# Moving a residual ahead of the maxima, and one product behind the last scores, in a two-layer adaLN transformer kernel

## The chip, the cores and the metric

The kernel runs on one core of one Trainium2 chip. The metric is device time in microseconds (us) for one launch, the median of several runs; lower is better.

## The reference

The model has two layers over eight sequences of 256 tokens with 256 channels. Each layer normalizes, scales and shifts its input by a conditioning vector, attends, adds the result through a gate, normalizes again, goes through a feed forward, and adds that through a second gate. Cut to what matters here:

```python
# layer 0
h = layernorm(x) * (1 + ca) + sa
x = x + ga * attention(h, Wq, Wk, Wv, Wo)      # 32 query heads, 8 key/value heads of width 8, rope, causal
h = layernorm(x) * (1 + cb) + sb
hidden = fwht(silu(h @ W1.T) * (h @ W3.T))     # 1024 wide, Walsh-Hadamard transform
x = x + gb * (hidden @ W2.T)                   # the residual that is moved
# layer 1
x = x + ga1 * attention1(modulated x)          # 16 query heads on one key/value head
x = x + gb1 * moe(modulated x)                 # 16 experts, 6 per token, and a shared expert
```

## The kernel before

Every engine's instruction stream is written out by hand, in the order in which the engine runs it, and semaphores tie the streams together. The part that matters is layer 0, which goes through eight turns, one for each sequence (`layer0_turns`). Turn `ia` does three things side by side: the layer 0 attention of sequence `ia` (`b`), the layer 0 feed forward of sequence `ia - 1` (`jf`), and pieces of layer 1 for sequences `ia - 2` and `ia - 3` (`c1` and `c2`). The last three down products of sequence `ia - 2` (`prev`), and the residual that closes its feed forward, also lie in turn `ia`.

A turn has three stretches.

- **The start.** TensorE (PE) projects queries, finishes the down products of `prev` (L1646), transposes the normalized rows, and makes the first gate and up product `gu0(jf, 0)` (L1587). VectorE (DVE) rotates queries and keys, and splits them into a high and a low part (`low_qk`, L1200, the last of them for its second block).
- **The maxima.** PE makes six groups of scores, `scores(0)` to `scores(5)` (masks at L1829, products at L1834 and L1837), into four PSUM banks. DVE reduces each group to row maxima, `maxima(n)` (L1237), four reductions a group, and frees the banks for the next group. Between the groups, lists written by hand say what else each engine does: `PE0_MAX` for PE (gate and up products "gu", down products "down"), `DVE0` for the feed forward tiles on DVE (`tile`, L1212 and L1213). The down product 0 of `jf`, behind `scores(2)`, starts to write PSUM bank `FO`, which still holds the finished feed forward of `prev`; it waits until `residual0(prev)` has read it (semaphore `ffn0_read`).
- **The contexts.** Eight groups `g` of transposed scores: PE makes a wide product of 1024 columns into the banks `SPA` (L1902, two instructions) and one of 512 into `SPB` (L1907), ScalarE (ACT) takes the exponential (L944, L949), GpSimd (POOL) masks (L717), PE multiplies by the values (`pv`, L1886 and L1889), and DVE copies the result out (L1311). The banks of `SPA` and `SPB` are those of the maxima, so the first wide product waits for the last maxima. `PE0_CTX` lists what PE does between `SPA` and `SPB` of a group. In group 1, PE also makes the product that ranks tokens for the experts of layer 1 (`rank`, L1748 to L1751), which waits for DVE's expert selection (`r_counts`, L1396); in group 2 it transposes the layer 1 input (L1574), and in group 3 it makes keys and values for layer 1 (L1693).

The residual has two halves. The first multiplies `FO` by the gate into `rope_tmp` (L1126) and stands behind `maxima(1)` and `tile(1)`. The second adds `rope_tmp` to the residual stream (L1131) and stands behind `tile(4)`, after all maxima. The second half raises `x_done`. SyncE (SP) waits for it before it loads the next gate row over the one in use, and layer 1's `mean` for the same sequence waits for it on DVE.

A turn number counts from 0. Turns 2 to 7 have a `prev`; turns 1 to 7 have a `jf`, and so a product `gu0(jf, 5)`.

Of the kernel before, what the change touches and what calls it, by code (L numbers as in the profile page):

```python
# [138 lines left out]
def wait(eng, sem, b, per, n):  # L139

    v = b * per + n
    if v > 0:
        eng.wait_ge(sem, v)
# [47 lines left out]
def adaln_two_layers(nc, x, consts, routeb, routef, padrows, cT, wmod, wq, wk, wv, wo, w13, w2, wk1, wv1, bcol1, wo1,  # L191
                     bo1, gate, moe, gate_rows, hs, xs, acc, out):
    ctx = ExitStack()
    with ctx:
# [255 lines left out]
        def chains(t):  # L450


            return (t - 2 if t >= 2 else None), (t - 3 if t >= 3 else None)

        def before(jf):

            return None if not jf else jf - 1
# [2 lines left out]

        PE0_MAX = {0: [("gu", 1)], 1: [("gu", 2)], 2: [("down", 0), ("gu", 3)], 3: [("down", 1)], 4: [("gu", 4)]}
        PE0_CTX = {0: [("down", 2)], 1: [("gu", 5)], 2: [("down", 3)], 3: [("down", 4)], 4: [("gu", 6)]}
        DVE0 = {0: 0, 1: 1, 2: 2, 3: 3}
        DVE0_CTX = {0: 5, 3: 6}
        ACT0_CTX = {1: [("high", 4), ("tanh", 5)], 2: [("high", 5)], 4: [("tanh", 6)], 5: [("high", 6)]}
# [596 lines left out]
        def _(dve):  # L1064
# [55 lines left out]
            def ffn_residual(layer, b, Y, used, per, read, half):  # L1120

                m = L[layer]["ffn"]
                if half != 1:
                    wait(dve, s[used], b, per, per)
                    wait(dve, m["gate_in"], b, 16, 16)
                    dve.tensor_tensor(Y, FO.rearrange("p (t d) -> p t d", t=TT),  # L1126
                                      spread(GB_[1][:, :].rearrange("p (a d) -> p a d", a=1), 1, TT), ALU.mult)\
                        .then_inc(s[read], 1)
                if half != 0:
                    wait(dve, s[read], b, 1, 1)  # L1130
                    dve.tensor_tensor(xboth(b), xboth(b), Y, ALU.add).then_inc(m["x_done"], 1)  # L1131
# [65 lines left out]
            def low_qk(b, c):  # L1197
                rows = P if c < 2 else 64
                wait(dve, s["qk_high"], b, 3, {2: 1, 0: 2, 1: 3}[c])
                dve.tensor_tensor(QL[0:rows, c, :], QR[0:rows, c, :], QH[0:rows, c, :].bitcast(F32),  # L1200
                                  ALU.subtract).then_inc(s["qk_split"], 1)
# [6 lines left out]
            def hidden0(b, j):  # L1208

                wait(dve, s["tanh"], b, HT, j + 1)  # L1210
                hid = HB[slot(j, HT)[0]][:, :]
                order(dve, dve.scalar_tensor_tensor(hid, hid, 1.0, GUP[j % 2][:, 0:T], ALU.add, ALU.mult))  # L1212
                dve.tensor_tensor(hid, hid, GUP[j % 2][:, T:2 * T], ALU.mult).then_inc(s["hid"], 1)  # L1213

            def residual0(b, half=None):
                ffn_residual(0, b, RT[:, :, :], "down_used", HT, "ffn0_read", half)

            def turn0(ia, jf, nxt):
                b, prev = ia, before(jf)
                c1, c2 = chains(ia)  # L1220

                def part(what, c):
                    if c is not None:
                        chain(what, c)

                def tile(j):
                    if jf is not None:
                        hidden0(jf, j)

                def maxima(n):  # L1230


                    c, u = n // 3, n % 3
                    for gg in range(4):
                        wait(dve, s["s_ps"], b, 3 * KV, 4 * n + gg + 1)
                        to = NM[:, 0, c, gg, :] if u == 0 else NM[:, 1, c, gg, 2 * u - 2:2 * u]
                        dve.tensor_reduce(to, B_MAX[gg].rearrange("p (r t) -> p r t", r=REP if u == 0 else 2),  # L1237
                                          AX.X, ALU.max, negate=True).then_inc(s["max_done"], 1)

                def split_maxima(c):  # L1240
                    wait(dve, s["max_done"], b, 3 * KV, 12 * c + 12)
                    wait(dve, s["nmT_ps"], b, 2, c)
                    nm = NM[:, :, c, :, :]
                    order(dve, dve.tensor_copy(NMS[:, :, c, 0, :, :], nm))
                    dve.tensor_tensor(NMS[:, :, c, 1, :, :], nm, NMS[:, :, c, 0, :, :].bitcast(F32), ALU.subtract)\
                        .then_inc(s["nm_split"], 1)

                if jf is not None:
                    mean(0, "ffn", jf)
                rotate(b, 0)  # L1250
                if jf is not None:
                    norm(0, "ffn", jf, XN[1])
                low_qk(b, 0)
                rotate(b, 1)
                if jf is not None:
                    low_hT(0, jf)
                low_qk(b, 1)
                if b == 0:
                    gates(0)
                for n in range(6):  # L1260
                    maxima(n)
                    if b == 0:

                        if n < 3:
                            mod_rows(1, n)
                        if n == 3:
                            mod_cols(1)
                            gates(1)
                    if n == 0:
                        part("mean2", c2)  # L1270
                    if n == 1:
                        part("norm2", c2)
                    if n == 2:
                        split_maxima(0)
                    if n == 4:
                        part("max2", c2)
                    if n == 5:
                        split_maxima(1)
                    if n in DVE0:
                        tile(DVE0[n])  # L1280
                    if n == 1 and prev is not None:
                        residual0(prev, 0)
                if b == 0:
                    dve.wait_ge(w2_split, 2)
                tile(4)
                if prev is not None:
                    residual0(prev, 1)
                part("mean", c1)
                part("route", c2)
                part("route2", c2)  # L1290

                def contexts(n):

                    tt, q = n % 2, n // 2
                    wait(dve, s["oT_ps"], b, 4, n + 1)
                    v = B_OT[n].rearrange("p (g r e) -> p g r e", g=4, r=REP)
                    rd = RD[:, tt, 4 * q:4 * q + 4, :]
                    order(dve, dve.reciprocal(rd, v[:, :, :, DH]))
                    for g in range(4):
                        ins = dve.tensor_tensor(  # L1300
                            CX[:, tt, (4 * q + g) * 32:(4 * q + g + 1) * 32].rearrange("p (r d) -> p r d", r=REP),
                            v[:, g, :, 0:DH],
                            spread(rd[:, g, :].rearrange("p (r o) -> p r o", o=1), 2, DH), ALU.mult)
                    ins.then_inc(s["ctx_done"], 1)

                for g in range(KV):
                    if g == KV - 1:
                        contexts(0)
                        contexts(1)
                    wait(dve, s["pv_ps"], b, KV, g + 1)  # L1310
                    dve.tensor_copy(OS[:, g, :], CTX[:, 0:T]).then_inc(s["o_done"], 1)  # L1311
                    if g == 0:
                        part("norm", c1)
                        part("place", c2)
                    if g in DVE0_CTX:
                        tile(DVE0_CTX[g])
                    if g == 1 and nxt is not None:
                        if nxt == 1:
                            dve.wait_ge(ld_rest, 112)
                        mean(0, "attn", nxt)  # L1320
                    if g == 4:
                        part("max", c1)
                    if g == 5 and nxt is not None:
                        norm(0, "attn", nxt, XN[0])
                    if g == 5:
                        part("softmax", c1)
                contexts(2)
                contexts(3)
                part("wo", c1)
                tile(7)  # L1330
                if nxt is not None:
                    if prev is not None:
                        wait(dve, L[0]["ffn"]["x_done"], prev, 1, 1)
                    start0(nxt)
                part("wo_add", c1)
                residual(b)
# [198 lines left out]
            for q in range(-2, NSH + NT):  # L1535
# [11 lines left out]
                n = late_at(q)  # L1547
# [17 lines left out]
        def _(pe):  # L1565
# [190 lines left out]
            def turn0(ia, jf, nxt):  # L1756
# [101 lines left out]
                for n in range(6):  # L1858
# [3 lines left out]
                    if n == 1:  # L1862
                        q_stack(3)
                    parts(PE0_MAX, n)
                    if b == 0:
# [28 lines left out]
                for g in range(KV):  # L1894
# [9 lines left out]
                    ins.then_inc(s["st_ps"], 1)  # L1904
                    parts(PE0_CTX, g)
                    wait(pe, s["exp_done"], b, 2 * KV, 2 * g)
# [244 lines left out]
```

## Time and profile before

| what | value |
|---|---|
| time, median of 3 runs | 1130.54 us (1122.22 to 1133.53) |
| time of the profiled execution | 1124.66 us |
| its span, first to last instruction | 1122.9 us |
| mean granted TensorE clock | 0.881 of full speed |
| PE, DVE, ACT, POOL busy | 84%, 63%, 41%, 41% of the span |

The profiled execution lies 5.88 us below the median. The granted clock has two levels, 1.0 (2.4 GHz) and 0.5 (1.2 GHz). A busy PE is not PE at its peak, since its matmuls overlap and their ends are modelled. The eight turns of layer 0 take the first 672 us or so of the span; the rest is the tail of layer 1 and its experts.

### The profile page before, as it was taken

What the parts mean: (1) busy time and instruction counts of PE and PEld (TensorE: products, weight loads), DVE (VectorE), ACT (ScalarE), POOL (GpSimd) and SP (SyncE); (2) the same over time, 40 slices, a digit from 0 to 9 for tenths busy, and PEclk for the clock granted to TensorE, in tenths of its full rate; (3) what the DMA queues carried; (4) which work ended last, traced back from release to release, by engine and by line L of the source; (5) the groups of instructions that cost most, each with busy time, mean ns of one, the idle gap of its engine ahead of it and who ended that gap; (6) DMA issues with size and microseconds to landing.
All of it is one profiled execution on the core that took longest, in us unless ns stands there. A gap on an engine that the chain in (4) does not pass through costs nothing. (4 is left out here: it accounts for less than half of the span.)

```text
span 1122.9 us, 21170 instructions
## 1 busy us (share of the span) xinstructions
PE 942.5 (84%) x6577; PEld 749.7 (67%) x6577; DVE 710.4 (63%) x2200; ACT 460.0 (41%) x1120; POOL 455.9 (41%) x479
## 2 busy tenths in 40 slices
PE   1579969899899889889889988686969999999960
PEld 0435746658658657657657668586968999999950
DVE  0671645746736756757748745488838777777747
ACT  0314324263343352353352434254527555555530
POOL 0133014150351561451352444453217676666750
PEclk9866979989869789789789898698979999999985
DMA  9981752705500010100100101652266777777768
GB/s 365 315 262 47 228 165 86 259 12 188 174 23 17 35 52 6 53 32 11 48 33 16 43 32 59 223 208 90 91 195 124 128 125 128 126 129 127 127 102 263
DMA packets 73049, 133.33 MB, mean 119 GB/s; under 512 B 8144, under 2 KB 63312, under 8 KB 71520
## 3 DMA queue, kind: packets, MB, share of 16 engines
q0 software_dynamic: 20736, 28.85, 14.8%
q1 hardware_dynamic: 42528, 50.69, 14.5%
q10 hardware_dynamic: 9680, 52.45, 13.8%
q8 instruction: 59, 0.97, 0.4%
q14 instruction: 46, 0.38, 0.1%
HBM read 96.27 MB, written 77.64 MB: 155 GB/s over the span
## 5 line engine op out<-in xcount | busy, mean ns | idle before, releaser
L761 POOL DMA_INDIRECT ffn_sums<-tile_y,tile_index x112 | 176.4, 1575 | 116.6 <-ACT tile_y L1003 52.0
L1982 PE MATMUL psum<-moe_weights,hT_ffn_high 128*128 (+1 forms) x576 | 135.8, 359 | 14.6 <-DVE hT_ffn_low L1532 14.6
L1237 DVE TENSOR_REDUCE minus_max<-psum 128x2 f32<-128x512 f32 (+1 forms) x192 | 119.1, 683 | 36.1 <-PE psum L1834 28.8
L658 POOL TENSOR_TENSOR hid_low<-hid,hid_high 128x256 fp32r<-128x256 f32 x64 | 46.8, 731 | 197.8 <-ACT hid_high L814 197.8
L687 POOL DMA_INDIRECT expert_rows<-token_rows,places x96 | 99.4, 1036 | 49.8 <-DVE places L1420 25.5
L717 POOL TENSOR_SCALAR_AFFINE_SELECT probs<-probs 128x512 f32<-128x512 f32 x128 | 82.0, 654 | 91.9 <-ACT probs L944 68.6
L1982 PEld LDWEIGHTS psum<-moe_weights,hT_ffn_high 128*128 128x128 f32 x576 | 94.6, 197 | 20.6 <-issue 11.8
L1982 PE MATMUL psum<-moe_weights,hid_high 88*128 (+1 forms) x576 | 106.2, 307 | 0.0
L944 ACT ACTIVATE probs<-psum 128x1024 f32<-128x1024 f32 x64 | 65.6, 1025 | 80.0 <-PE psum L1902 79.9
L1311 DVE COPY ctx_raw<-psum 128x256 f32<-128x256 f32 x64 | 27.1, 423 | 110.5 <-PE psum L1889 110.2
L980 ACT ACTIVATE hid<-psum 128x176 f32<-128x176 f32 x144 | 45.8, 318 | 93.4 <-PE psum L1982 93.1
L1982 PEld LDWEIGHTS psum<-moe_weights,hid_high 88*128 88x128 f32 x576 | 79.8, 196 | 0.6 <-issue 0.5
L1902 PE MATMUL psum<-q_stack,k_stack 26*128 26x512 f32 x128 | 55.5, 518 | 29.0 <-DVE minus_max L1237 14.5
L1532 DVE TENSOR_TENSOR hT_ffn_low<-psum,hT_ffn_high 128x256 fp32r<-128x256 f32 x128 | 54.2, 423 | 39.6 <-ACT hT_ffn_high L1011 39.4
L1343 DVE SCALAR_TENSOR_TENSOR hid<-hid,psum 128x176 f32<-128x176 f32 x144 | 48.3, 335 | 46.9 <-ACT hid L980 46.5
L1982 PE MATMUL psum<-moe_weights,hT_ffn_low 128*128 (+1 forms) x288 | 71.5, 330 | 0.0
L1587 PE MATMUL psum<-hT_ffn_high,w_high 128*128 128x256 f32 x256 | 62.1, 328 | 5.0 <-ACT hT_ffn_high L801 2.7
L2041 PE MATMUL psum<-ident,tile_rows 128*128 128x128 f32 x256 | 52.9, 289 | 14.5 <-DMA tile_rows<-expert_rows 9.2
L988 ACT ACTIVATE hid_high<-psum 88x256 fp32r<-88x256 f32 x144 | 54.8, 381 | 12.3 <-PE psum L2013 11.8
L1003 ACT ACTIVATE tile_y<-psum 128x256 f32<-128x256 f32 x112 | 43.1, 385 | 38.0 <-PE psum L1982 38.0
L1982 PE MATMUL psum<-moe_weights,hid_low 88*128 (+1 forms) x288 | 58.6, 286 | 0.0
L1011 ACT ACTIVATE hT_ffn_high<-psum 128x256 fp32r<-128x256 f32 x128 | 48.7, 381 | 23.6 <-PE psum L2041 13.4
(264 smaller groups left out, 2263.9 us busy)
## 6 DMA issues: line engine op xcount, KB each, us to landing
expert_rows<-in_padrows ACTq DMA_DIRECT2D x8, 4608.0 KB, 24.8
tile_rows<-expert_rows SPq DMA_DIRECT2D x112, 144.0 KB
acc_rows<-ffn_sums SPq DMA_DIRECT2D x24, 256.0 KB, 6.3
ffn_sums<-in_padrows ACTq DMA_DIRECT2D x2, 2048.0 KB, 36.1
moe_raw<-in_moe ACTq DMA_DIRECT2D x3, 1216.0 KB, 11.9
moe_raw<-in_moe ACTq DMA_DIRECT2D x2, 1824.0 KB, 14.0
setup_area<-in_wmod SPq DMA_DIRECT2D x2, 1536.0 KB, 12.8
moe_raw<-in_moe ACTq DMA_DIRECT2D x1, 2432.0 KB, 26.0
```

The source lines that it names most:

```text
L687: po.indirect_dma_start(xs[:, :], bass.IndirectOffsetOnAxis(ap=IDX[par][:, tt, k:k + 1], axis=0), HR[:, par, tt, :], None).then_inc(sent[p ...
L717: po.affine_select(out=pr, in_=pr, compare_op=ALU.is_ge, fill=0.0, base=0, pattern=[[0, REP], [1, P]], channel_multiplier=-1).then_inc(s[" ...
L761: po.indirect_dma_start(acc[i % SUMS][:, :], bass.IndirectOffsetOnAxis(ap=IX[:, i:i + 1], axis=0), YS[:, i % 4, :], None, compute_op=ALU.a ...
L944: nc.scalar.activation(PR[g % 2][:, 0:4 * T], SPA, ACT.Exp, scale=SC0).then_inc(s["exp_done"], 1)
L988: nc.scalar.activation(HH[q % 3][0:HK, :], BK[h_bank(q)][0:HK, 0:T], ACT.Copy, scale=0.5 if q < NSH else 1.0).then_inc(s["high"], 1)
L1011: nc.scalar.activation(HFH[:, u % 2, :], BK[a_bank(u)][:, 0:D], ACT.Copy).then_inc(s["x_high"], 1)
L1237: dve.tensor_reduce(to, B_MAX[gg].rearrange("p (r t) -> p r t", r=REP if u == 0 else 2), AX.X, ALU.max, negate=True).then_inc(s["max_done" ...
L1532: dve.tensor_tensor(HFL[:, u % 2, :], BK[a_bank(u)][:, 0:D], HFH[:, u % 2, :].bitcast(F32), ALU.subtract)\
L1587: ins = mm(out, w[wi], m[mi], start=first, stop=last)
L1902: ins = mm(SPA[:, i * 512:(i + 1) * 512], KST[R, c, 0:P], QST[R, c, 2 * i:2 * i + 2, :], start=True, stop=True)
L1982: ins = mm(out, x(k, xs_), w(k, ws), start=(first and n == 0), stop=(last and n == 5), skip_group_check=True)
L2041: ins = nc.tensor.transpose(BK[a_bank(u)][:, k * P:(k + 1) * P], XT[:, u % 4, k * P:(k + 1) * P], ident)
```

## The change

The two halves of `residual0(prev)` are joined and put right behind `low_qk(b, 1)`, ahead of `maxima(0)`. On PE, `gu0(jf, 5)` leaves group 1 of the contexts, where it stood between `SPA` and `SPB`, and goes behind `scores(5)`, ahead of the transposes of the layer 1 rows (`row`, L1738). Nothing else moves, and no wait is written anew: the residual still waits for all eight down products of `prev` and for its gate row, and `gu0(jf, 5)` still waits for tile 3.

```diff
-        PE0_MAX = {0: [("gu", 1)], 1: [("gu", 2)], 2: [("down", 0), ("gu", 3)], 3: [("down", 1)], 4: [("gu", 4)]}
-        PE0_CTX = {0: [("down", 2)], 1: [("gu", 5)], 2: [("down", 3)], 3: [("down", 4)], 4: [("gu", 6)]}
+        PE0_MAX = {0: [("gu", 1)], 1: [("gu", 2)], 2: [("down", 0), ("gu", 3)], 3: [("down", 1)], 4: [("gu", 4)], 5: [("gu", 5)]}
+        PE0_CTX = {0: [("down", 2)], 2: [("down", 3)], 3: [("down", 4)], 4: [("gu", 6)]}
...
                 low_qk(b, 1)
+                if prev is not None:
+                    residual0(prev)
                 if b == 0:
                     gates(0)
                 for n in range(6):
...
                     if n in DVE0:
                         tile(DVE0[n])
-                    if n == 1 and prev is not None:
-                        residual0(prev, 0)
                 if b == 0:
                     dve.wait_ge(w2_split, 2)
                 tile(4)
-                if prev is not None:
-                    residual0(prev, 1)
```

## Rows read from the trace of the kernel before

**Rows 1.** The page, busy time of each engine.

```profile
PE 942.5 (84%) x6577; PEld 749.7 (67%) x6577; DVE 710.4 (63%) x2200; ACT 460.0 (41%) x1120; POOL 455.9 (41%) x479
```

**Rows 2.** Windows, PE, turns 3 and 4: stretch, length, busy (count), clock, DMA share, GB/s.

```profile
265.82:351.00 85.18, 78.01 (x529) 0.82 0.38 123
351.00:432.17 81.17, 73.13 (x528) 0.87 0.09 32
```

**Rows 3.** Timeline, DVE, turn 4: start, us, instruction, count, idle before and releaser.

```profile
359.70 0.42 DVE L1200 TENSOR_TENSOR qk_low<-qk_rot,qk_high 128x256 fp32r<-128x256 f32 x1
362.56 2.48 DVE L1237 TENSOR_REDUCE minus_max<-psum 128x4 f32<-128x512 f32 x4 [2.44 <-PE psum L1834]
...
370.49 0.68 DVE L1126 TENSOR_TENSOR rope_tmp<-psum,gate_b_ffn 128x512 f32<-128x512 f32 x1
371.09 2.48 DVE L1237 TENSOR_REDUCE minus_max<-psum 128x2 f32<-128x512 f32 x4
...
377.13 0.69 DVE L1237 TENSOR_REDUCE minus_max<-psum 128x4 f32<-128x512 f32 x1 [2.34 <-PE psum L1834]
```

**Rows 4.** Timeline, PE, turn 4, the down product behind the third group of scores.

```profile
371.32 0.36 PE L1646 MATMUL psum<-w_hadamard_high,hid_high 128*128 128x256 f32 x1 [1.40 <-DVE rope_tmp L1126]
```

**Rows 5.** Tile `rope_tmp`, who waited for it: us and times.

```profile
  PE psum L1646: 7.8, 6
```

**Rows 6.** Timeline, PE, turn 4, from the last scores to the fifth context group.

```profile
383.71 0.66 PE L1738 MATMUL psum<-ident,hT 128*128 128x128 f32 x4
386.25 1.21 PE L1902 MATMUL psum<-q_stack,k_stack 26*128 26x512 f32 x2 [1.88 <-DVE minus_max L1237]
...
391.38 0.80 PE L1587 MATMUL psum<-hT_ffn_high,w_high 128*128 128x256 f32 x2
...
394.24 0.79 PE L1907 MATMUL psum<-q_stack,k_stack 26*128 26x512 f32 x1
...
396.17 0.73 PE L1902 MATMUL psum<-q_stack,k_stack 26*128 26x512 f32 x2
...
404.24 0.73 PE L1902 MATMUL psum<-q_stack,k_stack 26*128 26x512 f32 x2
```

**Rows 7.** Timeline, PE, turn 3, the same stretch.

```profile
301.05 0.73 PE L1902 MATMUL psum<-q_stack,k_stack 26*128 26x512 f32 x2 [1.88 <-DVE minus_max L1237]
...
304.52 0.80 PE L1587 MATMUL psum<-hT_ffn_high,w_high 128*128 128x256 f32 x2
...
309.77 1.22 PE L1902 MATMUL psum<-q_stack,k_stack 26*128 26x512 f32 x2
...
320.59 2.08 PE L1693 MATMUL psum<-hT,wk 128*128 128x256 f32 x4
...
324.06 0.73 PE L1902 MATMUL psum<-q_stack,k_stack 26*128 26x512 f32 x2
```

**Rows 8.** Timeline, DVE, turn 3, the residual's second half and the expert selection.

```profile
304.30 0.84 DVE L1131 TENSOR_TENSOR residual<-residual,rope_tmp 128x512 f32<-128x512 f32 x1
...
308.19 0.17 DVE L1396 TENSOR_TENSOR r_counts<-r_counts,r_selected_both 128x16 bf16<-128x16 bf16 x1
```

**Rows 9.** Windows, PE, stretches of one granted clock in turns 3 and 4, columns as in Rows 2.

```profile
303.30:323.70 20.40, 20.40 (x99) 0.50 0.09 28
...
371.60:374.90 3.30, 3.30 (x18) 0.50 0.20 66
...
385.20:395.40 10.20, 9.15 (x32) 0.50 0.14 47
395.50:415.90 20.40, 18.23 (x165) 1.00 0.10 34
```

**Rows 10.** Timeline, PE, first wide product of turn 1; first and third of turn 7.

```profile
156.96 1.19 PE L1902 MATMUL psum<-q_stack,k_stack 26*128 26x512 f32 x2 [7.70 <-issue]
...
629.38 0.72 PE L1902 MATMUL psum<-q_stack,k_stack 26*128 26x512 f32 x2 [1.88 <-DVE minus_max L1237]
...
638.33 0.73 PE L1902 MATMUL psum<-q_stack,k_stack 26*128 26x512 f32 x2
```

## The prediction

> **What bounds the kernel now.** PE is busy most of all engines, 84% of the span [rows 1], but that share mixes stages; what counts is who waits for whom inside a turn. I read, in this order, the windows by turn, DVE's and PE's timelines of turn 4, the list of who waits for the residual's tile, and the granted clock by stretch. Turn 4 lasts 81.17 us [rows 2]; turns 5 and 6 repeat it, and their rows are not shown. In the maxima DVE sets the pace: it runs back to back from the first reductions at 362.56 until it waits 2.34 us ahead of the fourth group at 377.13 [rows 3]. That wait starts on PE: down product 0 sat 1.40 us idle for the residual's multiplication [rows 4], 7.8 us over the six turns [rows 5]. After the last maxima PE again sat idle, 1.88 us, until DVE freed the banks [rows 6]. In the contexts PE, ACT and DVE hand work to each other, and the clock decides: in turn 3 it stood at half for 20.4 us, in turn 4 for 10.2 us, and then at full for 20.4 us [rows 9]. Turn 3 is 4.01 us longer than turn 4 [rows 2].
>
> **The residual, new place.** Between the last split, which ends at 360.12 (359.70 + 0.42), and the first reductions DVE waits 2.44 us for PE [rows 3]. The residual costs 0.68 + 0.84 us [rows 3, 8], with gaps some 1.6 us, and fits; 0.8 us of cover is left. Its wait for the down products is past: PE issues the last of them ahead of the stack products, the first gate and up product and the scores that DVE waits for. Queued behind it on DVE are only those reductions. Without the cover the price is 6 x 1.6 = 9.6 us. On SP the earlier `x_done` releases the next gate row, but that load stands in SP's order behind the row copies that need the last maxima, so it starts no earlier for it; nothing else in the step issues a DMA, and POOL's queue is not passed.
>
> **The residual, old place.** Down product 0 starts 1.40 us sooner. In turn 4 the clock fell to half at about 371.6, just after that gap, for 3.3 us [rows 9], and what PE did there would take half of it, 1.65 us less. From PE the fourth group can then start at 377.13 - 1.40 - 1.65 = 374.1. DVE itself was ready at 377.13 - 2.34 = 374.8 and has 0.6 us less to do (371.09 - 370.49) [rows 3], so 374.2. The later of the two gives 2.9 us; I take 2.8. In turns 3 to 6 the same stretch is at half clock; in turns 2 and 7 it is at full, and only the wait goes, 7.8 / 6 = 1.3 us. Sum: 4 x 2.8 + 2 x 1.3 = 13.8 us. The next groups are bound by DVE and hand this on to the first wide product. What is late next there is that product itself, still behind the last reduction.
>
> **Product 5, new place.** In group 1 it takes 2.86 us at half clock (391.38 to 394.24) [rows 6], so 1.43 at full. The gap ahead of the first wide product is 1.88 us [rows 6], so it fits with 0.4 left if the clock is full there, and makes that product 1.0 us late if it is half. ACT's row copy behind the delayed transposes still lies ahead of its first exponential. In turn 1 the gap is 7.70 us [rows 10].
>
> **Product 5, old place.** Without it `SPB` of group 1 starts up to 2.86 us sooner. What ends last next is `rank`, which waits for DVE's selection. In turn 3 the selection ends at 308.36, 7.31 us after the first wide product at 301.05 [rows 7, 8]; the residual's second half (0.84) no longer lies ahead of it, so 6.45, and with `rank` itself the third wide product comes some 6.7 us after the first. Now it comes 8.72 us after it in turn 3 [rows 7], 9.92 in turns 4 to 6 [rows 6], 8.95 in turn 7 [rows 10]. That gives 2.0 + 3 x 3.2 + 2.2 us. Turns 1 and 2 have no `rank`; there I take the product's own 2.8 us each (bounds 1.43 and 2.86, its two durations). Sum: 19.4 us. Both parts together would be 33 us, if the clock did as now.
>
> **What that does to the clock.** It won't, I think. Rows 9 and 6 show that in turn 4 the clock came back at about 395.4, just after product 5 had run dense for 2.86 us; turns 5 to 7 do the same. In turn 3 the same product ran from 304.52 on, inside the low stretch, and the clock stayed at half, though PE was busy for all of the 20.4 us [rows 7, 9], until the layer 1 key and value products that begin at 320.59. The wide scores, the value products and one down product of groups 1 to 3, which ran meanwhile, did not bring it back. After the change no gate and up product is left between the first wide product and those of group 3, and the wait for `rank` opens gaps of a few tenths to 1 us in group 1. Falls followed gaps of 1.40 and 1.88 us [rows 4, 6, 7]. I expect half clock from group 1 to group 3 in every turn, as in turn 3. Its price: from the third to the fifth wide product 8.07 us at full clock [rows 6], 14.29 at half [rows 7], so 6.2 us a turn. Turn 3 pays this already. Turns 4 to 7: 24.9 us. Turns 1 and 2 have less layer 1 work there; between 0 and 6.2 I take 5 each, nearer to the turn that shows it: 10. Against it, turn 3 needs 26.94 us from the fifth wide product to its end, turn 4 27.93 [rows 2, 6, 7]: 1.0 us back in four turns, 4 us. Together +31 us.
>
> The Trainium skill (TensorE: Matmul & The Clock Gate, "Why this matters for your kernels") has it that full clock is lost only by a long idle gap between bursts. The trace disagrees: gaps of under 2 us went ahead of the falls above, and turn 3 stayed at half while PE was never idle. By that rule the clock would hold after the change, which is the first rival.
>
> **Sum.** 1124.66 - 13.8 - 19.4 + 31 = 1122.5; I say 1122. The median of the runs is 5.9 us higher than the profiled run. A few more turns like turn 3, at 4.0 us each, would explain that, and the change makes all turns alike in this, so I add nothing.
>
> **The rivals.**
> - *The clock holds.* Then nothing of the 31 us is paid, and turn 3 also loses its own 6.2: 1124.66 - 33.2 - 6.2 = 1085; if it comes back halfway, in group 2, some 1104. For it: the wide gap ahead of the contexts is filled with dense work. Against it: turn 3, and that group 1 keeps less of PE's work than now. Chance 0.2.
> - *Slower: half clock already ahead of the contexts.* The new product 5 then costs 2.86 us in a 1.88 us gap, 1.0 us a turn, and group 0 runs at half as in turn 4 and not as in turn 3: third wide product 9.92 against 8.72 us after the first, 1.2 us more. Over seven turns 15.4 us: 1138, 1.2% above the profiled run of before. It decides if the clock falls before product 5 ends; in turn 4 it fell at 385.2, inside the gap that the product now fills. Chance 0.15.
> - *The residual is not covered:* scores of the first group come sooner than I think, or the reductions wait for the residual: 1122 + 9.6 = 1132. Chance 0.05.
>
> **How the numbers follow.** My forecast has 0.6, with a range of its own of 1113 to 1132: the unknown 0 to 6.2 us of turns 1 and 2, and one or two turns that regain the clock 3 us early. The 80% range goes from 1099 to 1138: it leaves out most of the first rival and the upper half of the second. A measurement of this kernel tells about 1% (11 us) from no change, since three runs already spread by 11.3 us. Faster than 1119.2: all of the first rival and a third of mine, 0.39. Slower than 1141.8: part of the second rival and the tail of mine, 0.13. Within 1%: 0.48.
>
> **What would show it.** `rope_tmp` keeps no one waiting any more, and L1131 runs ahead of the first maxima; the fourth group of maxima comes some 23.3 us after the turn's first query product, not 26.1 (377.13 - 351.00); L1587 appears between the last scores and the first wide product; the third wide product comes 6.7 us after the first. The step that I trust least is the clock: if the windows from the third to the fifth wide product show 1.0, the first rival holds, and if a window ahead of the first wide product shows 0.5, the second.

## The result, and the profile after

| | before | after |
|---|---|---|
| median of 16 runs each | 1130.40 us (1122.22 to 1133.63) | 1137.55 us (1130.04 to 1143.90) |
| ratio, 95% interval | | 1.0070 [1.0048, 1.0092] |
| profiled execution, span | 1124.66, 1122.9 | 1135.33, 1133.6 |
| mean granted clock | 0.881 | 0.869 |

The change makes the kernel 0.7% slower; 1122 us, a small gain, was forecast. Ratios here take a kernel's undisturbed runs alone, which leaves out three of the six runs of product 5 alone and one run each of the narrow filler and of product 6 in group 1.

In the kernel after, lines behind the edit stand two lines higher (L1902 is L1900, L1587 is L1585, L1646 is L1644, L1396 is L1394). Turn 4 starts at 349.36. First DVE's timeline, which answers to [rows 3]:

```profile
358.39 0.68 DVE L1126 TENSOR_TENSOR rope_tmp<-psum,gate_b_ffn 128x512 f32<-128x512 f32 x1
359.11 0.69 DVE L1131 TENSOR_TENSOR residual<-residual,rope_tmp 128x512 f32<-128x512 f32 x1
360.89 2.48 DVE L1237 TENSOR_REDUCE minus_max<-psum 128x4 f32<-128x512 f32 x4 [1.09 <-PE psum L1832]
...
372.57 2.48 DVE L1237 TENSOR_REDUCE minus_max<-psum 128x4 f32<-128x512 f32 x4
...
387.80 0.53 DVE L1393 TENSOR_TENSOR r_selected_both<-r_selected 128x16 bf16<-128x16 bf16 x1
388.37 0.66 DVE L1394 TENSOR_TENSOR r_counts<-r_counts,r_selected_both 128x16 bf16<-128x16 bf16 x1
```

Both halves of the residual are over at 359.80, and DVE still waits 1.09 us for the first scores: the new place is covered. The fourth group of maxima starts 23.21 us into the turn and waits for nobody; before, it came after 26.1 us with a wait of 2.34 [rows 3]. Who waits for the residual's tile now (that view's list). The six waits of PE of [rows 5] are gone. ACT's line belongs to the rotation, which writes the same tile; the last line is the wait for the very last residual, behind layer 0, which stood at 4.3 us before:

```profile
who waited for it (us, times):
  ACT qk_high L835: 44.0, 9
  PEld psum L2039: 4.2, 1
```

PE's timeline of turn 4, for [rows 6]:

```profile
379.05 0.51 PE L1585 MATMUL psum<-hT_ffn_high,w_high 128*128 128x256 f32 x2
...
381.68 0.73 PE L1900 MATMUL psum<-q_stack,k_stack 26*128 26x512 f32 x2 [0.54 <-DVE minus_max L1237]
...
385.88 0.87 PE L1884 MATMUL psum<-probs,v_aug 128*32 128x256 f32 x8 [0.73 <-POOL probs L717]
...
389.17 0.17 PE L1746 MATMUL psum<-r_selected,rank_rows 128*128 128x16 bf16 x1 [1.99 <-DVE r_counts L1394]
...
389.38 1.22 PE L1900 MATMUL psum<-q_stack,k_stack 26*128 26x512 f32 x2
...
403.60 0.73 PE L1900 MATMUL psum<-q_stack,k_stack 26*128 26x512 f32 x2
```

Product 5 fills the old gap, and the first wide product waits 0.54 us instead of 1.88. It comes 32.32 us into the turn, not 35.25. But the third comes 7.70 us after it, with PE idle for 1.99 us ahead of `rank`, and the fifth another 14.22 us later; before, that took 8.07 [rows 6]. The windows say why (columns as in [rows 2]; the first row is turn 4, the second its low stretch, the last three the low stretches of turns 1 and 7):

```profile
349.36:430.24 80.88, 74.21 (x528) 0.85 0.09 32
...
386.20:403.20 17.00, 15.01 (x82) 0.50 0.10 33
...
154.10:174.50 20.40, 16.69 (x80) 0.50 0.13 49
181.40:188.20 6.80, 6.80 (x47) 0.50 0.01 2
659.20:666.00 6.80, 6.43 (x47) 0.50 0.19 67
```

From group 1 to group 3 of turn 4 the clock stands at half, as forecast. This turn gains 2.9 us ahead of the first wide product and 2.2 behind it, and pays 6.2 for the clock.

### The profile page after: what moved, and what is told of

The parts are those of the page before. It is cut to its first block and busy times, and to the rows that moved or that the text cites. A ratio compares the mean times of both kernels' runs of the same rounds, so it can differ in the third digit from the quotient of the medians.

```text
span 1133.6 us, 21170 instructions
## 1 busy us (share of the span) xinstructions
PE 951.0 (84%) x6577; PEld 751.8 (66%) x6577; DVE 712.5 (63%) x2200; ACT 458.1 (40%) x1120; POOL 453.9 (40%) x479
## 5 line engine op out<-in xcount | busy, mean ns | idle before, releaser
L1237 DVE TENSOR_REDUCE minus_max<-psum 128x2 f32<-128x512 f32 (+1 forms) x192 | 119.1, 682 | 18.1 <-PE psum L1832 10.2
L717 POOL TENSOR_SCALAR_AFFINE_SELECT probs<-probs 128x512 f32<-128x512 f32 x128 | 79.7, 639 | 113.4 <-ACT probs L944 91.6
L1980 PEld LDWEIGHTS psum<-moe_weights,hT_ffn_high 128*128 128x128 f32 x576 | 94.2, 196 | 26.8 <-issue 18.1
L1900 PE MATMUL psum<-q_stack,k_stack 26*128 26x512 f32 x128 | 58.2, 541 | 19.1 <-ACT probs L944 6.6
L1585 PE MATMUL psum<-hT_ffn_high,w_high 128*128 128x256 f32 x256 | 57.5, 307 | 5.0 <-ACT hT_ffn_high L801 2.7
L1884 PE MATMUL psum<-probs,v_aug 128*32 128x256 f32 x512 | 53.2, 497 | 9.4 <-POOL probs L717 9.4
L988 ACT ACTIVATE hid_high<-psum 88x256 fp32r<-88x256 f32 x144 | 54.8, 380 | 12.8 <-PE psum L2011 12.2
```

What stands on the lines that cost most here:

```text
L717: po.affine_select(out=pr, in_=pr, compare_op=ALU.is_ge, fill=0.0, base=0, pattern=[[0, REP], [1, P]], channel_multiplier=-1).then_inc(s[" ...
L988: nc.scalar.activation(HH[q % 3][0:HK, :], BK[h_bank(q)][0:HK, 0:T], ACT.Copy, scale=0.5 if q < NSH else 1.0).then_inc(s["high"], 1)
L1585: ins = mm(out, w[wi], m[mi], start=first, stop=last)
L1884: mm(o[32 * r:32 * r + 32, :], VA[:, 0, g, :], pr[:, r * T:(r + 1) * T], start=True, stop=False, skip_group_check=True)
L1900: ins = mm(SPA[:, i * 512:(i + 1) * 512], KST[R, c, 0:P], QST[R, c, 2 * i:2 * i + 2, :], start=True, stop=True)
L1980: ins = mm(out, x(k, xs_), w(k, ws), start=(first and n == 0), stop=(last and n == 5), skip_group_check=True)
```

## The experiments

The theories, as the expectations name them. **A, the clock:** with product 5 gone from group 1, nothing there brings the clock back before group 3, and that costs more than the move wins. **B:** the residual's new place costs more than its old one. **C:** the loss is DVE's selection, slowed beside POOL's masks, and the clock only follows. **D and E:** chance of one profiled execution, in the turns or in the tail behind layer 0. **F:** any work that fills the wait for `rank` would do, since idleness is what counts.

**The residual alone** (the two lists of PE as before):

```diff
-        PE0_MAX = {0: [("gu", 1)], 1: [("gu", 2)], 2: [("down", 0), ("gu", 3)], 3: [("down", 1)], 4: [("gu", 4)], 5: [("gu", 5)]}
-        PE0_CTX = {0: [("down", 2)], 2: [("down", 3)], 3: [("down", 4)], 4: [("gu", 6)]}
+        PE0_MAX = {0: [("gu", 1)], 1: [("gu", 2)], 2: [("down", 0), ("gu", 3)], 3: [("down", 1)], 4: [("gu", 4)]}
+        PE0_CTX = {0: [("down", 2)], 1: [("gu", 5)], 2: [("down", 3)], 3: [("down", 4)], 4: [("gu", 6)]}
```

> The residual moves ahead of the maxima, product 5 stays in context group 1. Theory A (the clock): the residual's part gains what the prediction said, some 10 to 14 us, and the clock comes back after product 5 in group 1 as in the kernel before; about 1117 us, ratio 0.988, fourth group of maxima 23.2 us after the turn's first query product. Theory B (the residual's new place costs, and the loss of 7 us comes from it): not faster than before, 1130 us or more.

Measured 1112.25 us against 1131.43 for the kernel before, run again beside it; ratio 0.9818 [0.9783, 0.9854]. B falls: the residual's move is worth about 20 us. PE's timeline of its turn 4 (from 344.56), and two windows, the turn and its low stretch:

```profile
376.88 1.22 PE L1900 MATMUL psum<-q_stack,k_stack 26*128 26x512 f32 x2 [1.88 <-DVE minus_max L1237]
...
382.01 0.80 PE L1585 MATMUL psum<-hT_ffn_high,w_high 128*128 128x256 f32 x2
...
386.84 0.72 PE L1900 MATMUL psum<-q_stack,k_stack 26*128 26x512 f32 x2
...
394.87 0.73 PE L1900 MATMUL psum<-q_stack,k_stack 26*128 26x512 f32 x2
```

```profile
344.56:422.85 78.29, 71.38 (x529) 0.89 0.10 33
375.90:386.10 10.20, 9.22 (x34) 0.50 0.16 52
```

The first wide product comes 32.32 us into the turn here too. Product 5 runs in group 1 at half clock, the clock is back at 386.1, and from the third to the fifth wide product 8.03 us pass. The sums below take this kernel as the step between before and after.

**Product 5 alone** (the residual's two halves back among the maxima):

```diff
                 low_qk(b, 1)
-                if prev is not None:
-                    residual0(prev)
...
+                    if n == 1 and prev is not None:
+                        residual0(prev, 0)
...
                 tile(4)
+                if prev is not None:
+                    residual0(prev, 1)
```

> Product 5 moves behind the last scores, the residual stays as before. Theory A (the clock): the whole loss is here, and the residual's gain is missing: 1142 to 1152 us, granted clock 0.5 from context group 1 to group 3 in turns 4 to 7. Theory B (the loss is the residual's): 1115 to 1130 us, since a product leaves group 1 for a gap.

Ratio 1.0140 [1.0086, 1.0194], 15.8 us more; the six runs go from 1140.01 to 1163.11 us, with a median of 1154.96, 23.5 us above before. The loss is product 5's.

**A dense filler** (the changed kernel, with gate and up product 6 made once more in group 1 ahead of `rank`; its result is overwritten, and the work is extra):

```diff
+                    if g == 1 and jf is not None:
+                        wait(pe, s["hid"], jf, HT, 5)
+                        for h in range(2):
+                            product3(GUP[0][:, h * T:(h + 1) * T],
+                                     [((W13H[:, k, h, 6 * P:7 * P], W13L[:, k, h, 6 * P:7 * P]),
+                                       (HFH[:, k, :], HFL[:, k, :])) for k in range(KC)])
```

> The changed kernel with work added and nothing taken away: in context group 1, behind the value products and ahead of the ranking product, TensorE makes gate and up product 6 once more into its bank, and the result is written over by the real one later. Twelve more dense products of 256 columns in each of seven turns, 1.4 us at full clock, in a gap of 2 us. Theory A (the clock): full clock comes back by group 2, the third to the fifth wide product take 8 to 10 us and not 14.3, and the time falls by 15 to 30 us to some 1108 to 1122 although there is more work. Theory C (groups 1 to 3 are slow because the expert selection and the masks now meet, and the clock only follows): no gain, 1137 to 1145 us.

Measured 1108.90 us, ratio 0.9812 [0.9777, 0.9848]: a kernel that does more is 2.6% faster than the changed one (0.9812 / 1.0070). Turn 4 starts at 342.87; its PE timeline, and the windows of the filler and of what follows:

```profile
380.19 0.80 PE L1585 MATMUL psum<-hT_ffn_high,w_high 128*128 128x256 f32 x2
...
383.20 0.88 PE L1900 MATMUL psum<-q_stack,k_stack 26*128 26x512 f32 x2
...
391.42 0.73 PE L1900 MATMUL psum<-q_stack,k_stack 26*128 26x512 f32 x2
```

```profile
380.20:383.50 3.30, 3.30 (x22) 0.50 0.50 161
383.60:392.20 8.60, 8.60 (x65) 1.00 0.00 0
```

The clock is back behind the filler, and third to fifth takes 8.22 us, not 14.22. In turns 5 and 7 it came back only 5 us behind the filler (third to fifth 10.11 and 10.17 us). C falls as the main cause: the two selection steps last 0.53 and 0.67 us here as well, and the time is regained all the same.

**A narrow filler** (the changed kernel, with six products of 26 rows by 512 columns in the same place, never read):

```diff
+                    if g == 1 and jf is not None:
+                        wait(pe, s["hid"], jf, HT, 5)
+                        for i in range(6):
+                            mm(GUP[0], KST[R, c, 0:P], QST[R, c, 0:2, :], start=True, stop=True)
```

> The changed kernel with a filler in the same place as in the dense one, but of six products with 26 rows by 512 columns, written to the same bank and never read: as many columns, a fifth of the array's rows. Theory A (dense products bring the clock back): no gain, half clock to group 3, 1137 to 1147 us. Theory F (any work in the gap brings it back, since only idleness counts): like the dense filler, 1105 to 1115 us.

Measured 1135.06 us against 1128.36, ratio 1.0046 [1.0010, 1.0083], about as the changed kernel. Its turn 4, from 354.94:

```profile
392.21 2.60 PE L1913 MATMUL psum<-q_stack,k_stack 26*128 26x512 f32 x6
...
394.98 1.22 PE L1900 MATMUL psum<-q_stack,k_stack 26*128 26x512 f32 x2
...
409.51 0.79 PE L1900 MATMUL psum<-q_stack,k_stack 26*128 26x512 f32 x2
```

```profile
392.70:409.50 16.80, 16.80 (x73) 0.50 0.10 31
```

PE is busy for all 16.80 us of the low stretch, the wait for `rank` is filled for 2.60 us, and the clock stays at half; third to fifth takes 14.53 us. (In turn 6 the low stretch ended sooner, and it takes 10.15 us.) F falls. What the dense filler gives back is not the gap but the clock.

**Product 6 in group 1** (real work in product 5's old place):

```diff
-        PE0_CTX = {0: [("down", 2)], 2: [("down", 3)], 3: [("down", 4)], 4: [("gu", 6)]}
+        PE0_CTX = {0: [("down", 2)], 1: [("gu", 6)], 2: [("down", 3)], 3: [("down", 4)]}
```

> The changed kernel with product 6 moved from context group 4 to the place in group 1 that product 5 has left. Theory A (the clock): the dense product in group 1 brings the clock back as product 5 did before, and the gains of both moves stay: third wide product some 7.7 us after the first, fifth 8 to 9 us after the third, group 4 shorter by 1.5 us; 1095 to 1112 us. Theory C (selection and masks): group 1 gets longer again, 1130 us or more.

Measured 1116.68 us, ratio 0.9854 [0.9816, 0.9893], above the 1095 to 1112 us of theory A and no better than the residual alone. In turn 4 the product ran at full clock; the fall came later, behind a wait of 0.71 us for `rank`:

```profile
378.25 0.17 PE L1746 MATMUL psum<-r_selected,rank_rows 128*128 128x16 bf16 x1 [0.71 <-DVE r_counts L1394]
...
378.45 0.73 PE L1900 MATMUL psum<-q_stack,k_stack 26*128 26x512 f32 x2
...
391.12 0.73 PE L1900 MATMUL psum<-q_stack,k_stack 26*128 26x512 f32 x2
```

```profile
380.40:390.50 10.10, 10.10 (x52) 0.50 0.01 2
```

Third to fifth takes 12.67 us: 2.8 us gained up to the third wide product (7.15 us, not 9.96) are lost behind it. In turns 3 to 5 the dense product ran ahead of the fall and didn't prevent it. In turns 6 and 7 it ran inside the low stretch and didn't end it either (14.47 us).

**Before and after, profiled once more** (no edit in either):

> The kernel before, profiled once more, to see where its runs differ among themselves. Theory D (turns): a run near the median of 1130 us has two or three turns like turn 3, 4 us longer each, in layer 0. Theory E (the end): layer 0 takes as long as before, the last residual multiplication stands at 710 us, and what follows takes 416 to 420 us and not 412.5.

> The changed kernel, profiled once more. Theory A: turns 4 to 7 again have half clock from group 1 to group 3 and reach the fifth wide product 22 us after the first; 1132 to 1142 us.

They took 1122.24 and 1138.17 us. From the first query product of turn 1 to the last residual multiplication the first pair took 588.6 us (before) and 591.6 (after), the second 578.6 and 598.2; from there to the end 412.5 and 419.4, then 418.8 and 416.4. The second profile of after takes 14.53 us from third to fifth in turns 4 to 7, as A said. D and E spoke of a run near the median, and neither profile of before is one. What the four profiles do show is how far single ones differ: the tail by up to 7 us, layer 0 of one kernel by 10, and the first profile of before had a short tail and one long turn (turn 3, 85.18 us; 78.39 in the second). The medians of 16 runs don't rest on one execution. The second profile of before also shows the 1.40 us wait for the residual with the clock at full behind it, where [rows 9] had half:

```profile
366.60 0.35 PE L1646 MATMUL psum<-w_hadamard_high,hid_high 128*128 128x256 f32 x1 [1.40 <-DVE rope_tmp L1126]
```

```profile
365.30:368.60 3.30, 2.00 (x17) 1.00 0.22 75
```

**Products 6 and 7 each one place earlier** (product 6 in group 1, product 7 in group 4 and no longer between the two halves of the contexts):

```diff
-        PE0_CTX = {0: [("down", 2)], 2: [("down", 3)], 3: [("down", 4)], 4: [("gu", 6)]}
+        PE0_CTX = {0: [("down", 2)], 1: [("gu", 6)], 2: [("down", 3)], 3: [("down", 4)], 4: [("gu", 7)]}
...
-                if jf is not None:
-                    gu0(jf, HT - 1)
```

> The kernel with product 6 in group 1, and product 7 moved from behind the contexts to group 4, so that group 4 keeps a dense product and the end of the turn loses one. Theory A: a dense product in groups 1 and 4, the end of the turn 1.6 us shorter; 1100 to 1112 us. If the clock falls in groups 2 and 3 as it did with product 6 alone: 1110 to 1118 us.

Measured 1097.93 us (1090.59 to 1102.54) against 1128.36, ratio 0.9726 [0.9677, 0.9775]: faster than both kernels. Its turn 4 starts at 342.21:

```profile
377.90 0.80 PE L1585 MATMUL psum<-hT_ffn_high,w_high 128*128 128x256 f32 x2 [0.35 <-DVE hid L1213]
...
382.35 0.73 PE L1900 MATMUL psum<-q_stack,k_stack 26*128 26x512 f32 x2
...
390.42 0.73 PE L1900 MATMUL psum<-q_stack,k_stack 26*128 26x512 f32 x2
```

```profile
342.21:416.73 74.52, 68.82 (x529) 0.93 0.10 35
377.80:381.00 3.20, 3.10 (x13) 0.50 0.19 54
381.20:390.50 9.30, 9.30 (x85) 1.00 0.12 39
```

In this turn the fall came just ahead of product 6, and the clock was back behind it: third to fifth takes 8.07 us, as in before. Not every turn went so. In turns 6 and 7 product 6 ran at full clock and no fall followed (8.77 and 8.74 us); in turn 3 one did (12.71 us). Up to a turn's fifth wide product the order of work is the same as in the experiment above, where turns 3 to 7 took 12.67 to 14.47 us. So what stands in group 1 doesn't settle by itself where the clock falls, and why it held better here is not shown. From the fifth wide product to the end of the turn 26.31 us pass instead of 27.97 with the residual alone, with product 7 moved up.

## Why the prediction was wrong

The forecast was a change of -2.2 us, made of -13.8 for the residual and +11.6 for product 5 (-19.4 + 31; the table has its terms unrounded). By the medians the residual's move is worth -20.6 us (-1.82% of 1131) [-24.5, -16.5], and both together +7.2 us (1137.55 - 1130.40), so moving product 5 costs some +27.8. **The step that failed is the price of product 5's move**, put some 16 us too low; the residual's gain, 6.8 us too low, gave part of that back. The other 5.7 us of the miss in the time are the base, below. Taken alone, product 5's move cost 15.8 us by the ratio [9.7, 22] and 23.5 by the median of all six runs, so how far the two moves simply add is open; each of these is above 11.6, though that interval still holds it.

Where product 5's cost lies: the changed kernel less the one with the residual alone, from the starts of PE's first query product and of the first, third and fifth wide products (in turn 7 up to the last residual multiplication), us:

| stretch, turns 1 to 7 | forecast | after | after, second profile |
|---|---|---|---|
| to the first wide product | 0 | -1.2 | -1.1 |
| first to third | -19.4 | -18.1 | -17.5 |
| third to fifth | +34.9 | +37.7 | +41.5 |
| behind the fifth | -4.0 | +1.4 | +3.7 |
| sum | +11.5 | +19.9 | +26.6 |

Against the forecast, the stretch behind the fifth product is off by 5.4 and 7.7 us, and the one from the third to the fifth by 2.8 and 6.6: the clock cost more than the two terms that stood for it.

Point by point:

- **Residual, new place: right.** 0.8 us of cover was forecast to be left, 1.09 is. The fourth group of maxima was forecast at 23.3 us and came at 23.21. That rival (1132) falls.
- **Residual, old place: right in kind, too small.** Forecast 2.8 us a turn in turns 3 to 6; the first profiles show 2.9 to 3.0 in turns 4 to 6 and 2.1 in turn 3. Ahead of the first wide product, where the forecast put all of its 13.8 us, the residual alone gains 12.8 us on the first profile of before and 8.9 on the second. The medians give 20.6 us, the profiles of layer 0 -17.0 and -7.0; the rest of that gain I can't place, since it lies within the spread of single profiles.
- **Product 5, new place: right.** It ran at full clock (0.51 us a pair of products, not the 0.80 of [rows 6]) and left a gap of 0.54 us, 0.4 was forecast. So the rival with half clock ahead of the contexts falls. That its time, 1138, is what came, and that 1137.55 lies just inside the 80% range which it bounds, is luck.
- **Product 5, old place: near.** The third wide product was to come 6.7 us after the first and came 7.70. Of that 1.0 us, 0.85 are `r_selected_both` and `r_counts`, 0.53 + 0.66 us where they had 2 x 0.17 ([rows 8], and below). Turns 1 and 2 gained more than the 2.8 us that I took (2.9 and 4.5). And turns 5 and 6 took 10.27 and 10.36 us before, not the 9.92 that I read off turn 4.
- **The clock: right in kind, too small.** In turns 4 to 7 third to fifth costs 6.2 to 6.5 us more, 6.2 was forecast; turns 1 and 2 together 9.9, 10 was forecast. The first rival (1085) falls, and with it the rule of the Trainium skill quoted with it: no wait of PE between the first wide product and group 3 of turn 4 is over 2 us, and the clock fell. (The row cited advises against long idle gaps; that nothing else loses the clock was my reading of it.) Nor did the wait for `rank` bring the fall: in turn 4 the clock was at half from 386.2 on, and that wait began at 387.18, so of the waits shown only those of 0.54 and 0.73 us lay ahead of it. What I mis-sized is turn 3, counted as paying already: 85.18 us was one long turn. The second profile of after pays 6.1 us there; in the first the clock came back in group 2, and it pays 2.1. The sum rested on one row for a state of the clock that differs from execution to execution.
- **Behind the fifth product: wrong in sign.** "1.0 us back" in turns 4 to 7, 4 us, came to -1.3, -0.5 and -0.6 in turns 4 to 6, but +1.3 in turn 7, and turn 1 lost 2.8 and 6.4 us there, where the low stretch comes again or goes on (154.10 to 174.50 and 181.40 to 188.20 above). I had looked for the clock's price only between the third and the fifth product.
- **The base.** I made the sum on the profiled 1124.66 us and put the median, 5.9 us higher, down to a few long turns that the change would remove. In part it may be the short tail, which no edit in layer 0 touches: 412.5 us, where the other nine profiles have 411.9 to 419.4. No profile of a run near the median shows it. The step "I add nothing" had no row behind it.

## What to carry to other kernels

Moving a dense product out of a stretch of narrow ones can cost more at the clock than the move wins in order: here 18 us were won between two products and 39 to 45 lost behind them, and putting another dense product in its place turned +0.7% into -1.5%, with a second one moved up as well into -2.7%. Ask of each stretch at low clock which product stands ahead of its end, and if you move that one, time the kernel with a successor in its place; a successor alone won no more here than leaving product 5 where it was. A price for the clock should come from several turns and more than one profile, since the same instructions fell to half in one execution and not in the next.

## What the runs showed of the hardware

**VectorE beside GpSimd.** `r_selected_both` and `r_counts`, additions of 128x16 bf16 in SBUF, run 160 times in the ten profiles. The 61 that start while one of POOL's instructions runs take 0.49 to 0.67 us, and each ends within 0.03 us of the end of one of POOL's; the other 99 take some 0.17 us. POOL's timeline of the same stretch of the changed kernel:

```profile
387.10 1.21 POOL L717 TENSOR_SCALAR_AFFINE_SELECT probs<-probs 128x512 f32<-128x512 f32 x2
388.29 0.71 POOL L658 TENSOR_TENSOR hid_low<-hid,hid_high 128x256 fp32r<-128x256 f32 x1
```

The masks end at 388.31 and `hid_low` at 389.00; DVE's two steps end at 388.33 and 389.03, as if each had waited for POOL's instruction. Before, in turn 4, the first of them met none of POOL's:

```profile
393.73 0.17 DVE L1395 TENSOR_TENSOR r_selected_both<-r_selected 128x16 bf16<-128x16 bf16 x1
```

The Trainium skill (SBUF — State Buffer, "SBUF: two separate sides") has it that a DVE instruction with two SBUF inputs and a GpSimd instruction that reads SBUF take a shared pair of ports as an exclusive lock; these rows agree.

**The clock.** Six of the profiles have a dense product in group 1 (product 5, product 6 or the dense filler). In 35 turns it ran at least in part within a low stretch, and in 30 of them the granted clock was back at 1.0 within 2.2 us of its end; in the other five, turn 3 of [rows 9] among them, it took 4.8 to 16.7 us. Behind the narrow products of the filler, 2.60 us of them in turn 4 against 2.86 for product 5 [rows 6], it took 5.2 us in one turn and 11.7 or more in six. Where product 6 ran at full clock (seven turns), a fall before the fifth wide product followed in four. And a busy PE is no shelter: 16.80 of 16.80 us busy at 0.50.
